# One graph-network kernel: first-product weights loaded in two halves, degrees in column halves behind the transposes, layer-two scores taken between the residuals

## The chip, the cores and the metric

The kernel runs on all eight cores of one Trainium2 chip, two graphs to a core and no exchange between cores. The time is the device time of the slowest core, in microseconds (us). The engines are named as in the profile: PE is the tensor engine (PEld its weight loads), DVE the vector engine, ACT the scalar engine, POOL the GpSimd engine, SP the engine that issues most of the transfers.

## What is computed

Cut from the reference; 16 graphs of 512 nodes with 256 features, so per core two graphs:

```python
# layer 0
Ah  = A + eye
dh  = rsqrt(sum(Ah, -1))
x   = layernorm(x + relu((dh[:,:,None]*Ah*dh[:,None,:]) @ x @ kernel + bias))
# layer 1
Xw  = x @ Wv + bv;  sj = Xw @ aw[:d];  si = Xw @ aw[d:]
al  = A * exp(leaky_relu(sj[:,None,:] + si[:,:,None] + ab, 0.2))
T   = al / (sum(al, -1) + 1e-12)
x   = layernorm(x + relu(x@Wk0 + T@x@Wk1 + T@T@x@Wk2 + sum(bk)))
```

## The kernel before, in words

Each engine has a program of its own, a list of calls in the order in which that engine runs them; semaphores join them. No planner sets the order: the lists are written out by hand, and an instruction whose semaphore is late holds up everything behind it on its engine. A graph's 512 rows are four blocks of 128 (`NB`), its 256 features two blocks of 128 (`FB`); `g` is the graph, `i` or `j` the row block, `f` the feature block.

Products that need full accuracy from the fast number format are made in three passes: each operand is split into a high part (a copy by ACT or DVE, names `..._hi`) and a low part (the difference, names `..._lo`), and hi by hi, hi by lo and lo by hi are summed in one of the eight banks of the accumulator memory (`bank[0..7]`, 512 columns each). The matrix products with the adjacency, the degree sums and the transposes run in plain 32-bit form; one such product with the adjacency or for the degrees is two passes on PE.

The steps, with the names that the change and the prediction touch:

- **Loads.** SP issues x transposed for graph 0 in two halves (`xt[0]`, L207), for graph 1 in one piece (L208), the adjacency of graph 0 in two halves of 512 KB (`load_at`, L204), then the rest. ACT issues the first weights `kern_raw` in one piece of 256 KB (L533) and the small `vectors` (L534), then loads the table of the exponential.
- **First product** (`xk_hi_hi`, `xk_hi_lo`, `xk_lo_hi`, L249 to L262): twelve groups of four matmuls after 14 warm-up matmuls (L388). `high_kern` (L522) splits the weights per feature block.
- **Degrees** of graph 0. DVE adds row blocks in pairs (`sum_pair`, L632, 512 columns wide; the second pair waits for the second half of the adjacency). PE multiplies each pair sum by ones into bank 4 (`degrees`, L270, two matmuls of 512 columns, L398 and L399), DVE picks the diagonals (`pick_degrees`, L627, four instructions), POOL takes the power -1/2 (`root_degrees`, L912, first one block and then three), ACT scales the first product by it (`scale_xk`, L449). Between `degrees` and `aggregate` PE has the four transposes of `unturn_x` (L279) and the twelve small products of `score_weights` (L289).
- **Aggregation** (`aggregate`, L304), per row block four products. `aggregate(0, 0)` starts product `j` when `scale_xk(0, j)` is done. On DVE follow `make_h0` (L643), `make_r0` (L653, the residual), and the layer norm: `row_stats` (L659), `moments` (L663), `add_eps` (L667, two row blocks at a time). POOL makes the root and the shift (`root` L923, `make_shift` L930), ACT applies them (`norm_x1`, L512).
- **Into layer 1.** PE turns x1 (`turn_x1`, L316), ACT and DVE split it (`high_x1t` L454, `low_x1t` L672), PE multiplies by the last weights (`x1_w2`), whose two extra columns are the scores. DVE copies these out (`take_score`, L677), ACT and DVE split the rest (`high_v2` L458, `low_v2` L681). PE makes `x1_w10` (four products for each graph), which ACT copies out (`take_u`, L462), and spreads the scores (`spread_targets`, L356); ACT makes `leaky` and `exps`.

Waits of PE on banks that are used again, among others: `turn_x1(1, i)` waits for `v2_lo_done[0]` of `i // 2 + 2` (L313) and for its `norm_x1`; `x1_w10(1, 0)` waits until all four `take_u(0, ...)` are done (L342). The order of PE there is `x1_w2(0, 0..3)`, `x1_w10(0, 0)`, `spread_targets(0)`, `turn_x1(1, 0)`, `turn_x1(1, 1)`, `x1_w10(0, 1)`, `turn_x1(1, 2)`, `turn_x1(1, 3)`, `x1_w10(0, 2)`, `x1_w10(0, 3)`, `x1_w2(1, 0..3)`, `x1_w10(1, 0)` (L417 to L430). The order of ACT after `norm_x1(1, 2)` and `norm_x1(1, 3)` is L559 to L573, with `take_u(0, 0)` first and `take_u(0, 3)` thirteenth.

Of the kernel before, what the change touches and what calls it, by code (L numbers as in the profile page):

```python
# [37 lines left out]
def graph_layers(nc, x, x_t, adj_t, kern, bias, w2, w1, w0, wv_t, small, bk, out):  # L38
# [8 lines left out]
    DEG_BANK = 4  # L47
# [9 lines left out]
    with ExitStack() as ctx:  # L57
# [71 lines left out]
        ld_kern = sem("ld_kern")  # L129
# [55 lines left out]
        def agg_ps(g, i):  # L185
            return bank[AGG_BANKS[g][i]][:, 0:F]

# [44 lines left out]
        def _(pe):  # L232
# [31 lines left out]
            def degrees(g, h, n):  # L264

                if g == 1:
                    pe.wait_ge(deg1_done[0], NB)
                pe.wait_ge(const_done, 5)
                pe.wait_ge(blocks_summed[g], h + 1 if g == 0 else 3)
                last = pe.matmul(bank[DEG_BANK][:, :], ones[:, :], block_sum[g][h], start=(h == 0),  # L270
                                 stop=(h == n - 1))
                if h == n - 1:
                    last.then_inc(deg_done[g], 1)
# [19 lines left out]
            def aggregate(g, i, first=0, end=NB):  # L293

                if g == 0 and i >= 2 and first == 0:
                    pe.wait_ge(*((score_w_taken, 2) if i == 2 else (r0_done[0], 1)))
                if g == 1:
                    pe.wait_ge(*((deg1_done[1], NB), (h0_done[0], 3), (r0_done[0], 2), (xkd_done[1], 1))[i])
                pe.wait_ge(loop_added[g], i + 1)
                for j in range(first, end):  # L300
                    if i == 0:
                        pe.wait_ge(xkd_done[g], j + 1)
                    left = diag[g][:, i, :] if j == i else at[g][:, j, rows(i)]
                    last = pe.matmul(agg_ps(g, i), left, xkd[g][:, j, :], start=(j == 0), stop=(j == NB - 1))  # L304
                if end == NB:
                    last.then_inc(agg_done[g], 1)
# [91 lines left out]
            degrees(0, 0, 2)  # L398
            degrees(0, 1, 2)  # L399
            unturn_x(0)  # L400
            unturn_x(1)
            score_weights()
# [3 lines left out]
            degrees(1, 0, 1)  # L406
# [37 lines left out]
        def _(act):  # L444
# [75 lines left out]
            def high_kern(f):  # L520
                act.wait_ge(ld_kern, 16)
                act.activation(kern_hi[:, f, :], kern_raw[:, f, :], ACT.Copy).then_inc(kern_hi_done, 1)  # L522
# [10 lines left out]
            act.dma_start(kern_raw[:, :, :], kern).then_inc(ld_kern, 16)  # L533
# [18 lines left out]
            high_x1t(0, 1)  # L552
            norm_x1(1, 0)
            norm_x1(1, 1)
            for i in range(NB):
                high_v2(0, i)
# [44 lines left out]
        def _(dve):  # L601
# [20 lines left out]
            def pick_degrees(g):  # L622

                dve.wait_ge(deg_done[g], 1)
                dve.wait_ge(const_done, 5)
                for i in range(NB):
                    dve.tensor_tensor_reduce(deg_terms[:, i, :], bank[DEG_BANK][:, rows(i)], ident[:, :], 1.0, 1.0,  # L627
                                             ALU.mult, ALU.add, deg1[g][:, i:i + 1]).then_inc(deg1_done[g], 1)

            def sum_pair(g, h):  # L630
                dve.wait_ge(ld_at[g][h], 16)
                dve.tensor_tensor(block_sum[g][h], at[g][:, 2 * h, :], at[g][:, 2 * h + 1, :], ALU.add)\  # L632
                   .then_inc(blocks_summed[g], 1)

# [133 lines left out]
            sum_pair(0, 1)  # L768
# [35 lines left out]
            low_x1t(0, 1)  # L804
            make_r0(1, 2)
            row_stats(0, 1, 2)
            make_h0(1, 3)
            make_r0(1, 3)
            moments(0, 1, 2)
            row_stats(0, 1, 3)  # L810
            moments(0, 1, 3)
            add_eps(0, 1, 2, 2)
            take_score(0, 0)
            take_score(0, 1)
            take_score(0, 2)
            take_score(0, 3)
            sum_score_bias()
            source_scores(0)
            for i in range(NB):
                low_v2(0, i)  # L820
# [87 lines left out]
        def _(pool):  # L908
# [67 lines left out]
            root_degrees(0, 0, 1)  # L976
            root_degrees(0, 1, 3)
# [84 lines left out]
```

## Time and profile before

| | us |
|---|---|
| median of 3 runs (lowest to highest) | 83.27 (82.75 to 83.87) |
| the profiled execution, its own time | 83.38 |
| its span, first to last instruction, slowest core (core 2) | 81.6 |
| spans of the eight cores | 80.2 to 81.6 |
| busy on core 2: PE / DVE / ACT / POOL | 72.9 / 57.4 / 40.6 / 35.0 |

The span is what the trace covers; the time of the execution has 1.8 us more around it. Times in rows are microseconds from the start of the core's span. A row of the timeline has start, duration (us), engine, line, operation, output and inputs with their shape, the count of merged instructions, and in brackets idle time before it with what ended it. Instructions of one engine overlap in part, so the sum of a merged group is not four times one of them. TensorE's granted clock is full (1.00, that is 2.4 GHz) in every stretch up to 78 us on core 2.

### The profile page before, as it was taken

The numbers are of one execution on the slowest core, as the hardware profiler recorded it, in microseconds if no ns is written. First come the engines' busy times: TensorE is split into PE (matmuls) and PEld (weight loads), VectorE is DVE, ScalarE is ACT, GpSimd is POOL, SyncE is SP. The second block draws the span as 40 slices with busy tenths as digits, with TensorE's granted clock in tenths as the row PEclk, the third lists the DMA queues.
The fourth block names the chain that finished last, engine by engine and source line by source line (L and its number), as shares of the span: only waits on it lengthen the run. The fifth ranks groups of instructions, "written<-read, shape, count | busy, mean of one in ns | idle before, by whom it ended". The sixth has DMA issues, their size and how long they took to land.

```text
span 81.6 us, 1444 instructions; the slowest of 8 cores (80.2 to 81.6 us)
## 1 busy us (share of the span) xinstructions
PE 72.9 (89%) x460; PEld 64.4 (79%) x460; DVE 57.4 (70%) x181; ACT 40.6 (50%) x83; POOL 35.0 (43%) x63
## 2 busy tenths in 40 slices
PE   2998997799999999999899999999999999999300
PEld 2877893578868888996788988799999999999200
DVE  2009571361979985998448399849999889999960
ACT  1505500043306935154999999999824330244310
POOL 4000052597009989844223330120900395875550
PEclk9999999999999999999999999999999999999995
DMA  0799999999990000000000000000000000000642
GB/s 15 238 148 310 271 259 95 356 213 201 358 358 17 4 0 0 0 0 0 0 0 16 0 0 0 0 0 0 8 0 0 0 0 0 4 8 0 257 163 94
DMA packets 3704, 6.92 MB, mean 85 GB/s; under 512 B 496, under 2 KB 1904, under 8 KB 3696
## 3 DMA queue, kind: packets, MB, share of 16 engines
q1 hardware_dynamic: 3408, 6.55, 28.5%
q10 hardware_dynamic: 288, 0.27, 1.1%
q8 instruction: 4, 0.07, 0.3%
q14 instruction: 4, 0.03, 0.1%
HBM read 5.77 MB, written 1.05 MB: 84 GB/s over the span
## 4 chain that ended last, share of the span: by engine, by line
PE 66%; DMA 14%; DVE 8%; POOL 2%; issue 2%; SPq 2%; POOLq 1%; ACT 1%; DVEq 0%; ACTq 0%
PE bank L304 17%; PE bank L236 15%; PE bank L238 15%; PE bank L237 15%; DMA at<-in_adj_t 14%; PE bank L270 3%; PE bank L316 2%; POOL dh L912 2%; DVE r L643 1%; SPq L207 1%; DVE r L653 1%; DVE y L632 1%; POOLq L57 1%; DVE v_lo L681 1%; DVE t_lo L672 1%
## 5 line engine op out<-in xcount | busy, mean ns | idle before, releaser
L937 POOL TENSOR_TENSOR u<-u,bias 128x256 f32<-128x256 f32 x8 | 6.5, 809 | 14.3 <-ACT u L462 14.2
L304 PE MATMUL bank<-u,at 128*128 128x256 f32 x48 | 11.8, 381 | 0.2 <-ACT u L449 0.2
L304 PEld LDWEIGHTS bank<-u,at 128*128 128x128 f32 x48 | 8.9, 190 | 1.7 <-ACT u L449 0.6
L923 POOL TENSOR_TENSOR rstd<-var_eps,minus_half 128x1 f32<-128x1 f32 (+1 forms) x12 | 7.3, 610 | 6.4 <-DVE var_eps L667 6.3
L918 POOL TENSOR_TENSOR r<-at,ident 128x128 f32<-128x128 f32 x8 | 4.9, 626 | 11.3 <-DMA at<-in_adj_t 11.3
L238 PE MATMUL bank<-r_hi,m_lo 128*128 128x256 f32 x32 | 9.1, 283 | 0.0
L237 PE MATMUL bank<-r_lo,m_hi 128*128 128x256 f32 x32 | 9.1, 283 | 0.0
L236 PE MATMUL bank<-r_hi,m_hi 128*128 128x256 f32 x32 | 9.0, 283 | 0.0
L236 PE MATMUL bank<-v_hi,m_hi 128*128 128x258 f32 x32 | 9.0, 283 | 0.0
L238 PE MATMUL bank<-v_hi,m_lo 128*128 128x258 f32 x32 | 9.0, 281 | 0.0
L237 PE MATMUL bank<-v_lo,m_hi 128*128 128x256 f32 x32 | 9.0, 280 | 0.0
L449 ACT ACTIVATE u<-bank,dh 128x256 f32<-128x256 f32 x8 | 3.2, 473 | 10.1 <-POOL dh L912 10.1
L692 DVE TENSOR_TENSOR at<-at,e_exp 128x512 f32<-128x512 f32 x8 | 5.5, 689 | 3.4 <-ACT e_exp L484 3.3
L507 ACT ACTIVATE y<-r,shift,rstd 128x256 f32<-128x256 f32 x6 | 3.4, 596 | 8.1 <-POOL shift L930 8.1
L659 DVE BATCH_NORM_STATS2 stats<-r 128x6 f32<-128x256 f32 x16 | 6.6, 424 | 0.1
L236 PE MATMUL bank<-w_hi,t_hi 128*128 128x512 f32 x16 | 6.6, 411 | 0.0
L512 ACT ACTIVATE x<-r,shift,rstd 128x256 f32<-128x256 f32 x8 | 4.4, 600 | 4.0 <-POOL shift L930 4.0
L237 PE MATMUL bank<-w_lo,t_hi 128*128 128x512 f32 x16 | 6.3, 396 | 0.0
L388 PE MATMUL bank<-warm_up 128*128 128x512 f32 x14 | 5.0, 530 | 1.4 <-DVE warm_up L753 1.4
L238 PE MATMUL bank<-w_hi,t_lo 128*128 128x512 f32 x16 | 6.3, 393 | 0.0
L696 DVE TENSOR_TENSOR m_lo<-at,m_hi 128x512 fp32r<-128x512 f32 x8 | 6.2, 803 | 0.1
L236 PEld LDWEIGHTS bank<-r_hi,m_hi 128*128 128x128 f32 x32 | 6.1, 192 | 0.0
(95 smaller groups left out, 200.8 us busy)
## 6 DMA issues: line engine op xcount, KB each, us to landing
at<-in_adj_t SPq DMA_DIRECT2D x4, 512.0 KB, 11.6
x<-in_x SPq DMA_DIRECT2D x3, 256.0 KB, 13.8
xt<-in_x_t SPq DMA_DIRECT2D x2, 256.0 KB, 5.6
xt<-in_x_t SPq DMA_DIRECT2D x1, 512.0 KB, 7.5
e_leaky<-in_w SPq DMA_DIRECT2D x2, 256.0 KB, 14.2
out<-y SPq DMA_DIRECT2D x1, 512.0 KB, 3.0
out<-y SPq DMA_DIRECT2D x4, 128.0 KB, 2.0
bk_rep<-in_bk SPq DMA_DIRECT2D x1, 384.0 KB, 11.8
```

The source lines that it names most:

```text
L236: pe.matmul(dst[:, 0:r_hi.shape[-1]], l_hi, r_hi, start=(start and n == 0), stop=False)
L237: pe.matmul(dst[:, 0:r_lo.shape[-1]], l_hi, r_lo, start=False, stop=False)
L238: last = pe.matmul(dst[:, 0:r_hi.shape[-1]], l_lo, r_hi, start=False, stop=(stop and n == len(terms) - 1))
L304: last = pe.matmul(agg_ps(g, i), left, xkd[g][:, j, :], start=(j == 0), stop=(j == NB - 1))
L388: pe.matmul(bank[WARM_UP_BANK][:, :], warm_up[:, 0:P], warm_up[:, :], start=True, stop=True)
L512: act.activation(x1[g][:, i, :], r0[g][:, i, :], ACT.Identity, scale=rstd[0][g][:, i:i + 1], bias=shift[0][g][:, i:i + 1]).then_inc(x1_don ...
L659: dve.bn_stats(stats[layer][g][:, i, :], src[:, i, :]).then_inc(stat_done[layer][g], 1)
L692: dve.tensor_tensor(at[g][:, j, :], at[g][:, j, :], e_exp[:, j, :], ALU.mult).then_inc(s_done[g], 1)
L696: dve.tensor_tensor(s_lo[g][:, j, :], at[g][:, j, :], s_hi[g][:, j, :].bitcast(F32), ALU.subtract)\
L918: pool.tensor_tensor(diag[g][:, j, :], at[g][:, j, rows(j)], ident[:, :], ALU.add)\
L923: pool.tensor_tensor(rstd[layer][g][:, i:i + n], var_eps[layer][g][:, i:i + n], minus_half[:, 0:n], ALU.pow).then_inc(rstd_done[layer][g], n)
L937: pool.tensor_tensor(u10[g][:, i, 1, :], u10[g][:, i, 1, :], bias1[:, :], ALU.add)\
```

## The change

- ACT issues the weights of the first product in two loads of 128 KB with a semaphore each; `high_kern(f)` waits for its own half.
- On PE `unturn_x(0)` and `unturn_x(1)` go ahead of the degrees of graph 0. These become four matmuls of 256 columns, by column half `c`, in banks 4 and 3; `pick_degrees(0)` starts on the first half (two row blocks) when that half is done. The second pair sum on DVE is made in column halves. POOL takes the roots of two and two blocks instead of one and three. `aggregate(0, 1)` waits for the four picks, since it uses bank 3.
- On DVE the four `take_score(0, ...)` and two of the `low_v2(0, ...)` move up among the residuals and statistics of graph 1, ahead of `moments(0, 1, 3)` and `add_eps(0, 1, 2, 2)`; on ACT `high_v2(0, 0)` moves ahead of `norm_x1(1, 0)`.

The diff, with the context cut:

```diff
     XK_BANKS = (0, 1, 6, 7)
-    DEG_BANK = 4
+    DEG_BANKS = ((4, 3), (4, 4))
     SCORE_W_BANK = 5
...
-        ld_kern = sem("ld_kern")
+        ld_kern = [sem(f"ld_kern_{f}") for f in range(FB)]
         ld_wv, ld_w2, ld_w10 = sem("ld_wv"), sem("ld_w2"), sem("ld_w10")
...
+        def deg_ps(g, i):
+            b = bank[DEG_BANKS[g][i // 2]]
+            return b[:, rows(i % 2 if g == 0 else i)]
         def x_ps(i):
...
-            def degrees(g, h, n):
-                if g == 1:
-                    pe.wait_ge(deg1_done[0], NB)
+            def degrees0(h, c):
                 pe.wait_ge(const_done, 5)
-                pe.wait_ge(blocks_summed[g], h + 1 if g == 0 else 3)
-                last = pe.matmul(bank[DEG_BANK][:, :], ones[:, :], block_sum[g][h], start=(h == 0),
-                                 stop=(h == n - 1))
-                if h == n - 1:
-                    last.then_inc(deg_done[g], 1)
+                pe.wait_ge(blocks_summed[0], 1 if h == 0 else 2 + c)
+                last = pe.matmul(bank[DEG_BANKS[0][c]][:, 0:F], ones[:, :], block_sum[0][h][:, columns(c)],
+                                 start=(h == 0), stop=(h == 1))
+                if h == 1:
+                    last.then_inc(deg_done[0], 1)
+            def degrees1():
+                pe.wait_ge(deg1_done[0], NB)
+                pe.wait_ge(blocks_summed[1], 3)
+                pe.matmul(bank[DEG_BANKS[1][0]][:, :], ones[:, :], block_sum[1][0], start=True, stop=True)\
+                  .then_inc(deg_done[1], 1)
...
-                if g == 0 and i >= 2 and first == 0:
-                    pe.wait_ge(*((score_w_taken, 2) if i == 2 else (r0_done[0], 1)))
+                if g == 0 and i >= 1 and first == 0:
+                    pe.wait_ge(*((deg1_done[0], NB), (score_w_taken, 2), (r0_done[0], 1))[i - 1])
                 if g == 1:
...
                 xk_lo_hi(g, f)
-            degrees(0, 0, 2)
-            degrees(0, 1, 2)
             unturn_x(0)
             unturn_x(1)
+            for h in range(2):
+                for c in range(2):
+                    degrees0(h, c)
             score_weights()
...
             aggregate(0, 2, 0, 2)
-            degrees(1, 0, 1)
+            degrees1()
             aggregate(0, 2, 2, NB)
...
             def high_kern(f):
-                act.wait_ge(ld_kern, 16)
+                act.wait_ge(ld_kern[f], 16)
                 act.activation(kern_hi[:, f, :], kern_raw[:, f, :], ACT.Copy).then_inc(kern_hi_done, 1)
...
-            act.dma_start(kern_raw[:, :, :], kern).then_inc(ld_kern, 16)
+            for f in range(FB):
+                act.dma_start(kern_raw[:, f, :], kern[:, f, :]).then_inc(ld_kern[f], 16)
             act.dma_start(vectors[:, :], small).then_inc(ld_vectors, 16)
...
             high_x1t(0, 1)
+            high_v2(0, 0)
             norm_x1(1, 0)
             norm_x1(1, 1)
-            for i in range(NB):
+            for i in range(1, NB):
                 high_v2(0, i)
...
-                dve.wait_ge(deg_done[g], 1)
                 dve.wait_ge(const_done, 5)
                 for i in range(NB):
-                    dve.tensor_tensor_reduce(deg_terms[:, i, :], bank[DEG_BANK][:, rows(i)], ident[:, :], 1.0, 1.0,
+                    if i % 2 == 0:
+                        dve.wait_ge(deg_done[g], 1 + (i // 2 if g == 0 else 0))
+                    dve.tensor_tensor_reduce(deg_terms[:, i, :], deg_ps(g, i), ident[:, :], 1.0, 1.0,
                                              ALU.mult, ALU.add, deg1[g][:, i:i + 1]).then_inc(deg1_done[g], 1)
...
                    .then_inc(blocks_summed[g], 1)
+            def sum_pair_columns(c):
+                dve.wait_ge(ld_at[0][1], 16)
+                dve.tensor_tensor(block_sum[0][1][:, columns(c)], at[0][:, 2, columns(c)], at[0][:, 3, columns(c)],
+                                  ALU.add).then_inc(blocks_summed[0], 1)
...
             sum_pair(0, 0)
-            sum_pair(0, 1)
+            sum_pair_columns(0)
+            sum_pair_columns(1)
             pick_degrees(0)
...
             low_x1t(0, 1)
+            take_score(0, 0)
             make_r0(1, 2)
             row_stats(0, 1, 2)
+            take_score(0, 1)
             make_h0(1, 3)
             make_r0(1, 3)
+            take_score(0, 2)
             moments(0, 1, 2)
             row_stats(0, 1, 3)
+            take_score(0, 3)
+            low_v2(0, 0)
+            low_v2(0, 1)
             moments(0, 1, 3)
             add_eps(0, 1, 2, 2)
-            take_score(0, 0)
-            take_score(0, 1)
-            take_score(0, 2)
-            take_score(0, 3)
             sum_score_bias()
             source_scores(0)
-            for i in range(NB):
-                low_v2(0, i)
+            low_v2(0, 2)
+            low_v2(0, 3)
             low_x1t(1, 0)
...
                 add_loop(0, j)
-            root_degrees(0, 0, 1)
-            root_degrees(0, 1, 3)
+            root_degrees(0, 0, 2)
+            root_degrees(0, 2, 2)
             for j in range(NB):
...
             root_degrees(1, 0, 2)
```

## Rows read from the trace of the kernel before

**Rows 1.** Spans and mean granted clock of the cores, the two slowest.
```profile
core 1: 81.1 us, clock 0.989
core 2: 81.6 us, clock 0.990
```

**Rows 2.** Windows of core 2: stretch, length, busy us per engine, PEclk, DMA share, GB/s.
```profile
19.00:34.00 15.00, 15.00 (x73) 12.69 (x73) 11.76 (x38) 6.46 (x13) 10.05 (x15) 1.00 0.36 122
34.00:48.00 14.00, 13.57 (x88) 11.97 (x88) 9.71 (x32) 11.33 (x25) 5.68 (x11) 1.00 0.01 2
```

**Rows 3.** Timeline of core 2, first product, degrees and start of the aggregation.
```profile
6.71 0.71 PE L249 MATMUL bank<-kern_hi,t_hi 128*128 128x256 f32 x4 [0.23 <-ACT kern_hi L522]
7.04 0.76 DVE L619 TENSOR_TENSOR kern_lo<-kern_raw,kern_hi 128x256 fp32r<-128x256 f32 x2
...
13.93 0.69 DVE L632 TENSOR_TENSOR y<-at 128x512 f32<-128x512 f32 x1 [2.21 <-DMA at<-in_adj_t]
...
14.77 1.10 PE L270 MATMUL bank<-y,ones 128*128 128x512 f32 x2 [0.97 <-DVE y L632]
...
15.70 0.60 PE L279 MATMUL bank<-ident,xt 128*128 128x128 f32 x4
...
15.90 0.29 DVE L627 CUSTOM_DVE_ANT_0 deg_terms<-bank,ident 128x128 f32<-128x128 f32 x1 [1.28 <-PE bank L270]
...
16.12 0.28 DVE L627 CUSTOM_DVE_ANT_0 deg_terms<-bank,ident 128x128 f32<-128x128 f32 x1
16.14 0.95 PE L289 MATMUL bank<-vectors,e_exp 128*128 128x2 f32 x8
...
18.49 1.99 PE L304 MATMUL bank<-u,at 128*128 128x256 f32 x8 [0.20 <-ACT u L449]
```

**Rows 4.** The chain that ended last, on core 1: start, duration, what.
```profile
1.64 8.23 DMA xt<-in_x_t
...
13.65 1.73 PE bank L270 x4
...
15.84 0.56 POOL dh L912
...
17.46 0.48 ACT u L449
...
17.99 4.15 PE bank L304 x18
```

**Rows 5.** Timeline of core 2, PE from the spread of the scores on.
```profile
38.09 0.60 PE L356 MATMUL bank<-ident,score 128*128 128x128 f32 x4
39.11 0.66 PE L316 MATMUL bank<-ident,x 128*128 128x128 f32 x4 [0.42 <-DVE v_lo L681]
...
41.00 0.60 PE L316 MATMUL bank<-ident,x 128*128 128x128 f32 x4
...
47.12 0.40 PE L236 MATMUL bank<-w_hi,t_hi 128*128 128x512 f32 x1
```

**Rows 6.** Timeline of core 2, DVE at the end of the residuals of graph 1.
```profile
37.51 0.17 DVE L667 TENSOR_SCALAR var_eps<-mean_var 128x2 f32<-128x2 f32 x1
37.59 0.35 DVE L677 COPY score<-bank 128x2 f32<-128x2 f32 x4
...
38.31 1.41 DVE L681 TENSOR_TENSOR v_lo<-bank,v_hi 128x256 fp32r<-128x256 f32 x4
...
45.16 0.16 DVE L677 COPY score<-bank 128x2 f32<-128x2 f32 x1 [0.20 <-PE bank L238]
```

**Rows 7.** Timeline of core 2, POOL and ACT from the last root of layer 0 on.
```profile
37.83 0.71 POOL L923 TENSOR_TENSOR rstd<-var_eps,minus_half 128x2 f32<-128x2 f32 x1 [2.04 <-DVE var_eps L667]
...
38.93 1.09 ACT L512 ACTIVATE x<-r,shift,rstd 128x256 f32<-128x256 f32 x2
39.93 0.57 ACT L462 ACTIVATE u<-bank 128x512 f32<-128x512 f32 x1
...
46.15 0.65 ACT L462 ACTIVATE u<-bank 128x512 f32<-128x512 f32 x1
```

## The prediction

> **What bounds the kernel now.** The first view to read is that of the cores, since the slowest counts: core 2 with a span of 81.6 us, core 1 close behind with 81.1 [rows 1]. Then the windows: from 34 to 48 us PE is busy 13.57 of 14.00 us, and 15.00 of 15 in the window before [rows 2], so PE is full once the aggregation runs. What can be won is the way to the first aggregation, and the 0.43 us missing in that window. For the first, the reader takes the timeline of core 2 and the chain of core 1, for the second the timelines of PE, DVE, POOL and ACT.
>
> On core 2 PE waits 0.97 us for the second pair sum, which starts when the adjacency has landed (13.93) and takes 0.69 [rows 3]. On core 1 nothing is waited for there: PE goes from the first product straight into the four passes of the degrees, 1.73 us from 13.65, and the chain before that leads to the load of xt for graph 1 [rows 4]. The chains of the other six cores also run through the four passes without a wait. So there are two kinds of core, with different gains.
>
> **Weights in two loads: nothing on the two slowest cores.** On core 2 the first group of matmuls waits 0.23 us for the high part of the weights [rows 3]. An earlier half could save at most that there, and the adjacency load (13.93) takes it back, as does xt of graph 1 on core 1 [rows 4]: the bytes ahead of these are the same. Below nothing: one more issue on ACT's queue pushes the `vectors` load and the table load back by one issue; both are wanted only microseconds later. I take 0, ends 0.2 faster and 0.2 slower (the size of that wait).
>
> **Degrees, a core that waits for nothing (core 1).** The four transposes, 0.44 us (15.70 to 16.14 [rows 3]), now come first. The passes are the same 1.73 us in sum, eight of half the width. The first column half is complete after the transposes and three of four matmuls, 0.44 + 3 x 0.43 = 1.73 us, so just where all of it was complete before. POOL starts one pick later (15.90 to 16.12, 0.22 [rows 3]) and takes two blocks in about 0.71 [rows 7] where one took 0.56 [rows 4]. From the root's start at 15.84, with 0.48 for ACT [rows 4] and 0.2 for two hand-overs between engines (17.46 + 0.48 to 17.99 is 0.05, the slowest below 0.15): 15.84 + 0.22 + 0.71 + 0.48 + 0.2 = 17.45 for the first product of the aggregation, which takes about 0.45, so the second starts at 17.9. Before, it started at 17.99 after the root of three blocks [rows 4]. The other two blocks come off POOL 0.8 later, in time for the third product. Gain 0.1; ends 0 and 0.3. The score products still end before 17.4, so the transposes cost nothing by moving. POOL's loop additions for graph 1, queued behind the roots, move by under 0.2 and are not late.
>
> **Degrees, a core that waits for the adjacency (core 2).** PE now spends the wait on the transposes. A half of the pair sum takes about 0.38 (0.76 for two of that width [rows 3]): ready at 14.31, PE at 14.46 (0.15 to release, from 14.62 to 14.77 [rows 3]), complete 0.43 and a tail of 0.24 (1.10 less 2 x 0.43) later at 15.13, where it was 15.87. Two picks take 0.51, the root 0.71, ACT 0.48, four hand-overs some 0.1 each: first product at 17.23, second at 17.7, where it was 18.49 [rows 3]: gain 0.8. The second half follows 0.4 later and hides behind the first; so does the new wait of `aggregate(0, 1)` for the picks, over 2 us early. The least I allow is 0.4, the most 1.1.
>
> **Scores between residuals: one stall goes, another comes.** PE's stall is at `turn_x1(1, 0)`: the score transposes end issuing at about 38.53, and it starts at 39.11, released by the second `low_v2` [rows 5]. With two `low_v2` moved up (they begin about where `add_eps` stood, at 37.4, and take 0.35 each, so 38.15), PE goes on at 38.53: 0.58 us won at this place.
>
> But DVE does this in front of `add_eps(0, 1, 2, 2)`, and behind that hangs a chain: `add_eps` at 37.51 [rows 6], POOL's root at 37.83, ACT's `norm_x1(1, 2)` at 38.93, `take_u(0, 0)` at 39.93, `take_u(0, 3)` 46.15 to 46.80 [rows 7]. Twelve starts lie between 39.93 and 46.15, one every 0.52 us where one takes 0.57 to 0.65, and none has idle time before it: ACT is full there, and what comes late stays late. New in front of `add_eps`: four copies (0.35 as a pack) and two low parts (2 x 0.35, of 1.41 for four) [rows 6], 1.05 us as averages. The averages hold each pack's tail, which overlaps with the next instruction, and the new ones partly fill a wait of DVE for its own last statistics; I take 0.85, nearer to the averages than to the lowest. Lowest: the two low parts alone, 0.7. Highest: every copy at the price of a lone one, 0.16 [rows 6], 4 x 0.16 + 0.70 = 1.34.
>
> Then the pair of `norm_x1(1, 2)` and `norm_x1(1, 3)` starts at 39.78 and ends at 40.87. PE reaches `turn_x1(1, 2)` at about 40.4 (41.00 before [rows 5], less 0.58) and waits for these two, 0.3 to 0.5 in all, so 0.1 to 0.3 of the 0.58 is left. And `take_u(0, 3)` ends at 46.80 + 0.85 = 47.65. `x1_w10(1, 0)` waits for it and started at 47.12 [rows 5], 0.3 behind it. It now starts at 47.65 + 0.15 = 47.8: 0.7 later than before, whatever PE had won. Queued behind it on PE are all products to the end, and PE has no idle time there to give back. So this part costs every core 0.7, between 0.5 and 1.2 by the bounds above. If ACT's lateness had cover, the part would gain up to 0.58.
>
> The price of the copies is where a rule speaks against the change. The rows show 0.35 for four in a pack and 0.16 for one alone [rows 6]. The Trainium skill ("Perfetto Trace Analysis", section "Optimizing Scalar/DVE Operations") gives some 125 ns of overhead for each DVE instruction on accumulator memory and advises grouping. By its figure, as an estimate, four scattered copies are 0.5, the part costs 1.0 and the time is 83.8; no row here has them scattered.
>
> **Sum.** Core 1: 81.1 - 0.1 + 0.7 = 81.7. Core 2: 81.6 - 0.8 + 0.7 = 81.5. Core 1 is now the slowest, 0.1 above core 2 before: 83.38 + 0.1 = 83.5 for the profiled execution, which stands 0.1 above the median of the runs (83.27). I predict 83.5 us.
>
> **Rivals.**
> - *ACT catches up, all gains stay.* If the chain behind `add_eps` has cover, PE keeps 0.58. Core 1: 81.1 - 0.1 - 0.58 = 80.4, core 2 80.2; 83.38 - 1.2 = 82.2. For it: ACT's first instruction there follows `add_eps` through POOL, idle for 2.04 us before the root [rows 7], so the chain is made of waits as much as of work. Against it: ACT's close starts from 39.93 on.
> - *The stall only moves to `turn_x1(1, 2)`.* PE loses again exactly what it won, and `take_u(0, 3)` is in time. Core 1: 81.0, core 2: 80.8; 83.38 - 0.6 = 82.8. For it: `x1_w10(1, 0)` has 0.3 of slack [rows 5, 7], and `add_eps` may be less late than I count. Against: it would have to be under 0.3 late, with two low parts of 0.33 or more in front.
> - *Slower: scattered copies at the lone price.* Place: DVE between `low_x1t(0, 1)` and `add_eps(0, 1, 2, 2)`. `add_eps` is 1.34 late, `x1_w10(1, 0)` starts at 46.80 + 1.34 + 0.15 = 48.3, 1.17 later. Core 1: 81.1 - 0.1 + 1.17 = 82.2; 83.38 + 0.6 = 84.0. It decides from about 0.12 us a copy. Against: four in a pack show 0.09.
> - *The column halves don't gain.* If the adjacency lands as late for both halves and the root of two blocks comes no earlier, core 2 keeps its start: 81.6 + 0.7 = 82.3, 84.1 us. Against: the wait of 0.97 is plain in the rows.
>
> **How the numbers follow.** Forecast 0.5; ACT catches up 0.12; stall moves 0.13; lone price 0.17; halves don't gain 0.08. Which core gets its loads last differs between executions (82.75 to 83.87), which adds some 0.4 either way. The range from 82.2 to 84.3 takes in all the cases and leaves out their outer halves of noise. About 2% is what a measurement of this kernel can tell from no change: 1.67 us, so below 81.6 or above 84.95. No case reaches either; for what I have not seen I keep 0.05 on each side and 0.90 within.
>
> **What would show it.** On a core with late adjacency, transposes ahead of the degrees and the aggregation 0.8 us earlier after the landing; elsewhere 0.1. No stall at `turn_x1(1, 0)`, a shorter one at `turn_x1(1, 2)` and `turn_x1(1, 3)`. `add_eps` to `norm_x1(1, 2)` still 1.4 us, ACT without idle time to `take_u(0, 3)`, and PE waiting for it at `x1_w10(1, 0)` by 0.5 us or more. I am wrong if PE enters `x1_w10(1, 0)` without a wait, or if the cores without a load wait get faster.

## The result, and the profile after

The changed kernel takes 85.19 us (median of four runs, 84.91 to 86.16) where the kernel before takes 83.48 (82.75 to 83.87). The ratio is 1.0236, with a 95% interval from 1.0122 to 1.035. The interval lies above 1, so the change is slower; whether by as much as 2% stays open. The forecast was 83.5, its range ended at 84.3. All ratios here are of executions in the faster of the chip's two states; of kernel 3 below too few of them were left for one.

The view of the cores shows that this is not the work of one core. The two slowest spans, after:

```profile
core 1: 83.4 us, clock 0.982
core 3: 83.6 us, clock 0.980
```

Core 1 stood at 81.1 before [rows 1]. On this core PE ends 62.13 us behind the last matmul of the first product before (75.78 less 13.65, from the single instructions) and 64.11 after (78.11 less 14.00): 1.98 us lost, where 0.6 was forecast for this core (0.7 less 0.1). The waits of PE on core 1 after, as engine, line, releaser, us in total, times, longest:

```profile
PE bank L313 <- ACT u L459: 0.6, 1, 0.6
PE bank L240 <- ACT u L472: 0.5, 1, 0.5
PE bank L240 <- DVE t_lo L690: 0.5, 1, 0.5
```

The first line is the wait for the first `scale_xk`. The second is the wait for `take_u(0, 3)` that the prediction named. The third is new: a product with W2 waits for the low part of x1, `low_x1t(0, 1)`. In the timeline of PE on core 1 (start, duration, what, idle time and its releaser):

```profile
36.36 0.39 PE L240 MATMUL bank<-w2s_hi,t_hi 128*128 128x258 f32 x1 [0.46 <-DVE t_lo L690]
...
39.30 0.60 PE L365 MATMUL bank<-ident,score 128*128 128x128 f32 x4
39.74 0.60 PE L325 MATMUL bank<-ident,x 128*128 128x128 f32 x4
...
41.64 0.90 PE L325 MATMUL bank<-ident,x 128*128 128x128 f32 x4
...
48.83 0.50 PE L240 MATMUL bank<-w_hi,t_hi 128*128 128x512 f32 x1 [0.54 <-ACT u L472]
```

`turn_x1(1, 0)` now follows the score transposes without a stall (39.30 to 39.74, 0.44; 1.02 before [rows 5]), and `x1_w10(1, 0)` waits 0.54. But PE had already lost more than a microsecond ahead of that. The reader finds the reason on DVE. First the kernel before, DVE on core 1 at the end of the aggregation of graph 0:

```profile
25.17 0.48 DVE L643 SCALAR_TENSOR_TENSOR r<-bank,dh,bias 128x256 f32<-128x256 f32 x1
25.69 0.43 DVE L653 SCALAR_TENSOR_TENSOR r<-r,x 128x256 f32<-128x256 f32 x1
26.03 0.48 DVE L643 SCALAR_TENSOR_TENSOR r<-bank,dh,bias 128x256 f32<-128x256 f32 x1
26.55 0.42 DVE L653 SCALAR_TENSOR_TENSOR r<-r,x 128x256 f32<-128x256 f32 x1
```

and POOL's `low_w2s` there:

```profile
26.63 1.48 POOL L952 TENSOR_TENSOR w2s_lo<-e_exp,w2s_hi 128x516 fp32r<-128x516 f32 x1
```

The same five instructions after, DVE and POOL:

```profile
25.69 0.48 DVE L661 SCALAR_TENSOR_TENSOR r<-bank,dh,bias 128x256 f32<-128x256 f32 x1
26.21 0.42 DVE L671 SCALAR_TENSOR_TENSOR r<-r,x 128x256 f32<-128x256 f32 x1
26.71 0.48 DVE L661 SCALAR_TENSOR_TENSOR r<-bank,dh,bias 128x256 f32<-128x256 f32 x1
27.23 1.47 DVE L671 SCALAR_TENSOR_TENSOR r<-r,x 128x256 f32<-128x256 f32 x1
```

```profile
27.14 1.27 POOL L973 TENSOR_TENSOR w2s_lo<-e_exp,w2s_hi 128x516 fp32r<-128x516 f32 x1
```

The four DVE rows are `make_h0(0, 2)`, `make_r0(0, 2)`, `make_h0(0, 3)` and `make_r0(0, 3)`. Before, `make_r0(0, 3)` starts 0.08 us ahead of `low_w2s` and takes 0.42; POOL's instruction is the one drawn out, to 1.48. After, POOL starts 0.09 ahead; its instruction takes 1.27 and DVE's 1.47, 1.05 more. The order turned because `make_h0(0, 3)` starts 0.50 behind `make_r0(0, 2)` where it was 0.34. All eight cores show this. The chain of waits of core 1, after (start, duration, what), calls the gap "issue", time in which nothing that the profile shows is waited for:

```profile
25.69 0.49 DVE r L661
26.24 0.47 issue
26.71 0.49 DVE r L661
27.23 1.47 DVE r L671
```

So there are three questions: what the long `make_r0(0, 3)` costs, where the gap of 0.47 comes from, and what the scores part costs by itself.

### The profile page after: what moved, and what is told of

The parts are those of the page before. It is cut to its first block, busy times and chain, and to the rows that moved or that the text cites. A ratio compares the mean times of both kernels' runs of the same rounds, so it can differ in the third digit from the quotient of the medians.

```text
span 83.6 us, 1457 instructions; the slowest of 8 cores (82.6 to 83.6 us)
## 1 busy us (share of the span) xinstructions
PE 73.9 (88%) x464; PEld 65.9 (79%) x464; DVE 59.3 (71%) x182; ACT 40.8 (49%) x83; POOL 35.0 (42%) x63
## 3 DMA queue, kind: packets, MB, share of 16 engines
HBM read 5.77 MB, written 1.05 MB: 82 GB/s over the span
## 4 chain that ended last, share of the span: by engine, by line
PE 47%; DVE 15%; ACT 12%; DMA 10%; issue 6%; POOL 4%; SPq 1%; POOLq 1%; DVEq 0%; ACTq 0%
PE bank L240 12%; PE bank L242 11%; PE bank L241 11%; DMA xt<-in_x_t 10%; PE bank L313 5%; DVE r L671 3%; ACT u L472 3%; DVE stats L677 3%; POOL rstd L944 2%; ACT x L522 2%; ACT e_leaky L484 2%; ACT t_hi L464 2%; DVE r L661 2%; DVE deg_terms L640 2%; PE bank L272 2%
```

## Experiments

The table gives, for all kernels, medians over the eight cores, worked out from the starts of single instructions. A: first `turn_x1(0, 0)` to the first W2 product. B: from there to the score transposes of graph 0. C: from there to `turn_x1(1, 0)`. D: score transposes of graph 0 to PE's end. E: `add_eps(0, 1, 2, 2)` to PE's end. r0: duration of `make_r0(0, 3)` on core 1. Ratio to the kernel before, with its interval.

| kernel | A | B | C | D | E | r0 | ratio |
|---|---|---|---|---|---|---|---|
| before | 4.14 | 4.46 | 1.03 | 38.20 | 38.77 | 0.42 | 1 |
| after | 4.73 | 5.18 | 0.43 | 38.81 | 38.64 | 1.47 | 1.0236 (1.0122 to 1.035) |
| 1 scores part alone | 4.14 | 4.46 | 0.44 | 38.78 | 38.64 | 0.43 | 1.0085 (1.0039 to 1.0132) |
| 2 degrees part alone | 4.74 | 5.18 | 1.03 | 38.20 | 38.77 | 1.48 | 1.0172 (1.0077 to 1.0266) |
| 3 after, `low_w2s` waits | 4.14 | 4.72 | 0.44 | 38.80 | 38.63 | 0.42 | none |
| 4 before, memset ahead of `make_h0(0, 3)` | 4.64 | 5.19 | 1.03 | 38.19 | 38.77 | 1.48 | 1.026 (1.0155 to 1.0366) |
| 5 after, waits of picks as before | 4.62 | 5.18 | 0.43 | 38.79 | 38.61 | 1.47 | 1.0208 (1.016 to 1.0256) |
| 6 as 5, `take_u(0, 3)` early | 4.63 | 5.18 | 0.43 | 38.81 | 38.63 | 1.49 | 1.0218 (1.0159 to 1.0277) |
| 7 as 1, `take_u(0, 3)` early | 4.14 | 4.46 | 0.44 | 38.77 | 38.63 | 0.42 | 1.0072 (1.0026 to 1.0119) |
| 8 before, waits of picks swapped | 4.14 | 4.58 | 1.02 | 38.19 | 38.77 | 0.42 | 1.0005 (0.9961 to 1.0048) |
| 9 before, one wait more | 4.14 | 4.46 | 1.03 | 38.19 | 38.77 | 0.42 | 1.0045 (1.0003 to 1.0087) |
| 10 after, one memset later | 4.14 | 4.56 | 0.44 | 38.80 | 38.62 | 0.42 | 1.0128 (1.0063 to 1.0194) |
| 11 split load alone | 4.14 | 4.47 | 1.02 | 38.19 | 38.77 | 0.42 | 1.0041 (1.0 to 1.0081) |
| 12 as 10, scores as before | 4.14 | 4.56 | 1.03 | 38.20 | 38.77 | 0.42 | 1.0027 (0.9984 to 1.007) |
| 13 before, one memset more | 4.63 | 5.18 | 1.03 | 38.20 | 38.78 | 1.48 | 1.0121 (1.0077 to 1.0164) |
| 14 after, two memsets more | 4.14 | 4.57 | 0.43 | 38.83 | 38.64 | 0.42 | 1.0078 (1.0029 to 1.0127) |
| 15 as 7, `take_score` early | 4.14 | 4.46 | 0.43 | 38.79 | 38.64 | 0.42 | 1.0064 (1.0022 to 1.0106) |
| 16 all mendings | 4.14 | 4.46 | 0.44 | 38.81 | 38.65 | 0.42 | 1.0045 (1.0 to 1.009) |
| 17 `add_eps` ahead of the copies | 4.14 | 4.47 | 1.82 | 38.98 | 39.57 | 0.42 | 1.0134 (1.0072 to 1.0195) |
| 18 `add_eps` behind three copies | 4.14 | 4.47 | 0.49 | 38.20 | 38.66 | 0.42 | 0.9984 (0.9934 to 1.0034) |

For kernel 3 its trace stands alone. Loads land at other times in each execution and move all of PE with them, so the columns tell kernels apart better than the ratio does.

### Which part brings which loss, and whether `low_w2s` is the cause (1 to 4)

**1.** The scores part of the change alone, on the kernel before (the edits of `take_score`, `low_v2`, `high_v2` as in the diff of the change).

> The scores part alone, on the kernel before. Theory (two separate losses: about 1.2 us in which DVE's make_r0(0,3) is blocked behind POOL's low_w2s, set off by the degrees part, and about 0.6 us from the scores part through ACT): make_r0(0,3) takes its 0.42 us and low_w2s starts behind it, PE's stall at turn_x1(1,0) is gone, PE waits about 0.5 us for take_u(0,3) at x1_w10(1,0), and the time is 0.6 us above the kernel before, 84.1 beside 83.5 (ratio 1.005 to 1.010). Rival (the scores part makes the whole loss, as it also moves high_v2(0,0) ahead of norm_x1(1,0) on ACT): 85.0 or more, ratio over 1.015. Rival (ACT would have caught up without the other loss): no wait at x1_w10(1,0) and 82.9 or less.

**2.** The degrees part alone: the edits of `degrees`, `sum_pair_columns`, `pick_degrees` and `root_degrees`.

> The degrees part alone (halves, transposes ahead, roots of two), with the weights in one load and the scores as before. Theory: make_h0(0,3) starts 0.50 us behind make_r0(0,2) where it was 0.34, low_w2s starts first, make_r0(0,3) takes 1.47 us, turning of x1 to the first W2 product is 4.7 us and not 4.15, the products up to the spread of the scores 4.9 to 5.2 and not 4.46, the time 0.9 to 1.3 us above the kernel before (84.4 to 84.8). Rival (the collision needs the scores part or the split load too): make_r0(0,3) 0.42 us, time 83.2 to 83.6.

**3.** The changed kernel with one wait more.

```
             def low_w2s():
                 pool.wait_ge(w2s_hi_done, 1)
+                pool.wait_ge(h0_done[0], NB)
```

> The changed kernel with one wait more: POOL's low_w2s waits until make_h0(0,3) is done, so that DVE's make_r0(0,3) starts first. Theory (who starts first of the two holds the other off): make_r0(0,3) back to 0.42 us, low_w2s about 1.48, the stages back to 4.15 and 4.46 us, PE still waits 0.5 to 0.7 us for take_u(0,3) at x1_w10(1,0); 83.9 to 84.2 us where the changed kernel has 85.2. Rival (the long make_r0(0,3) is a result of PE or memory traffic at that place and not of low_w2s): it stays at 1.47 and the time at 85.2. Rival (the lost microsecond was hidden behind ACT's chain anyway): make_r0(0,3) short and the time still 85.0 or more.

**4.** The kernel before with a small DVE instruction ahead of `make_h0(0, 3)`.

```
+            dve.memset(deg_terms[:, 0, :], 0.0)
             make_h0(0, 3)
```

> The kernel before with one small DVE instruction more (a memset of 128 elements a partition of a scratch tile) ahead of make_h0(0,3), so that make_r0(0,3) comes some 0.1 to 0.2 us later. Theory (a lead of 0.09 us decides): low_w2s now starts first, make_r0(0,3) takes about 1.47 us, and the kernel loses 0.9 to 1.3 us for an instruction of 0.1: 84.4 to 84.8 where it has 83.5. Rival (the block comes with something else of the change): make_r0(0,3) 0.42 us, and 83.5 to 83.7 us.

In the columns all four went as the first theory says, but for B in 3; the time of 4, with a median of 85.1 us, came out above the 84.4 to 84.8 expected. The losses are separate: A and B are longer in 2 and untouched in 1, D is longer in 1 and untouched in 2. The pair is the cause of what the changed kernel loses in A and of most of what it loses in B: with the wait of 3, `make_r0(0, 3)` is back at 0.42, A at 4.14, and B at 4.72 (0.26 of B stays, since DVE is still late by the gap and by 0.1 in the picks). In 4 a memset of 0.17 us costs the kernel before 1.2 us of A and B, with nothing of the change in it. The memset delays `make_h0(0, 3)` and also moves it one place back in DVE's stream, which is enough by itself, as 13 shows below; so 4 shows that the collision needs nothing of the change, and not that a delay of 0.1 us makes it. Its DVE rows on core 1 from the memset on; `make_r0(0, 2)` starts at 25.71, and `make_h0(0, 3)` again 0.50 behind it:

```profile
26.12 0.17 DVE L786 MEMSET deg_terms<- 128x128 f32 x1
26.21 0.48 DVE L643 SCALAR_TENSOR_TENSOR r<-bank,dh,bias 128x256 f32<-128x256 f32 x1
26.73 1.48 DVE L653 SCALAR_TENSOR_TENSOR r<-r,x 128x256 f32<-128x256 f32 x1
```

### Where the gap comes from (5, 8 to 10, 13, 14)

The first theory of the gap was the order of two waits: in `pick_degrees` the change waits for the constants first and for the degrees second, and DVE then starts its first pick of graph 1 some 0.1 us later behind PE. **5** gives the changed kernel the old order, **8** gives the kernel before the new one.

```
# 5
-                dve.wait_ge(const_done, 5)
                 ...
-                    if i % 2 == 0:
-                        dve.wait_ge(deg_done[g], 1 + (i // 2 if g == 0 else 0))
+                dve.wait_ge(deg_done[g], 1)
+                dve.wait_ge(const_done, 5)
                 ...
+                    if g == 0 and i == 2:
+                        dve.wait_ge(deg_done[g], 2)
# 8
-                dve.wait_ge(deg_done[g], 1)
                 dve.wait_ge(const_done, 5)
+                dve.wait_ge(deg_done[g], 1)
```

> The changed kernel with the two waits of pick_degrees in the order of before (degrees first, constants second, and no second wait for graph 1). Theory (in the changed kernel DVE takes its first pick of graph 1 0.10 us later behind PE, because the wait for the degrees is now an instruction of its own; from that make_h0(0,3) finds its sum ready and starts 0.50 behind make_r0(0,2), and low_w2s gets ahead of make_r0(0,3)): first pick 0.20 us behind PE's end of the degrees as before, make_h0(0,3) 0.34 behind make_r0(0,2), make_r0(0,3) 0.42 us, PE's stages 4.15 and 4.46 us as before; only the scores part's 0.6 is left, 84.0 to 84.3 us. Rival (the number of DVE instructions or the halves themselves shift make_h0(0,3)): 0.50 and 1.47 us stay, 85.0 or more.

> The kernel before with nothing but the two waits of pick_degrees swapped (constants first, degrees second), as many instructions as before. Theory (the order of the two waits makes DVE 0.10 us late behind PE, and that flips the pair): first pick 0.31 us behind PE's end of the degrees, make_h0(0,3) 0.50 behind make_r0(0,2), make_r0(0,3) 1.47 us, 1.2 to 1.4 us slower than before (84.8 to 85.1, ratio 1.014 to 1.018). Rival (the count of instructions or the split of the degrees does it): make_r0(0,3) 0.42 us and no more than 0.1 to 0.2 us slower.

That theory fell twice: `make_r0(0, 3)` stays at 1.47 in 5 and at 0.42 in 8. All that the order does is 0.12 of B in 8 (4.58) and 0.11 of A in 5 (4.62). What the kernels with the gap share is that `make_h0(0, 3)` stands one place further back in DVE's stream: 57 DVE records lie ahead of `make_r0(0, 2)` in the changed kernel, 56 before. The sum of the second pair of blocks is two instructions there. So the second theory is the position. **9** adds a wait to the kernel before, **10** takes one of the first memsets of the changed kernel from the start to a later place.

```
# 9
             sum_pair(0, 1)
+            dve.wait_ge(ld_at[0][0], 16)
             pick_degrees(0)
# 10
                 for g in range(GRAPHS):
                     dve.memset(v2_hi[g][:, :, F:F + 1].bitcast(F32), 1.0)
-                    dve.memset(v2_hi[g][:, :, F + 1:NE].bitcast(F32), 0.0)
+                dve.memset(v2_hi[0][:, :, F + 1:NE].bitcast(F32), 0.0)
 ...
             make_h0(1, 1)
+            dve.memset(v2_hi[1][:, :, F + 1:NE].bitcast(F32), 0.0)
```

> The kernel before with one DVE wait more, on a load that has long landed, far ahead of the place in question. Theory (DVE's queue hands out nothing for some 0.5 us at one position of its instruction stream; in the kernel before this falls behind the start of make_h0(0,3) and is hidden, one instruction more and it falls in front of it): make_h0(0,3) 0.50 us behind make_r0(0,2), low_w2s ahead of make_r0(0,3), which takes 1.47 us; 1.2 to 1.4 us slower for one wait that waits for nothing, 84.7 to 85.0 us, ratio 1.013 to 1.018. Rival (the gap belongs to the degrees part, its halves, banks or order): make_r0(0,3) 0.42 us and the time of before.

> The changed kernel with one of DVE's five memsets at the start (the zeros of v2_hi of graph 1) moved behind make_h0(1,1), so that make_h0(0,3) stands at the position in DVE's stream that it had before. Theory: make_h0(0,3) 0.34 us behind make_r0(0,2), make_r0(0,3) 0.42 us, stages of PE back to 4.15 and 4.46 us (or some 0.1 more, as the first pick of graph 1 is still 0.1 late), PE waits 0.5 us for take_u(0,3); 1.2 to 1.3 us below the changed kernel, 83.9 to 84.2 us, ratio to before 1.006 to 1.010. Rival: 0.50, 1.47 and 85.0 us or more.

9 told nothing: its trace has the same 56 records, so the wait added no instruction that the trace records. 10 is as expected in the trace: 0.34, 0.42, A 4.14; its ratio of 1.0128 is above the 1.006 to 1.010 expected, which its interval takes in. To be sure that it is the count and not the memset, **13** adds one instruction to the kernel before, which must hurt, and **14** adds two to the changed kernel, which must help. The memset of the zeros for graph 1 is cut into pieces, the elements are the same.

```
# 13
+                dve.memset(v2_hi[1][:, 0:1, F + 1:NE].bitcast(F32), 0.0)
+                dve.memset(v2_hi[1][:, 1:NB, F + 1:NE].bitcast(F32), 0.0)
# 14
+                dve.memset(v2_hi[1][:, 0:1, F + 1:NE].bitcast(F32), 0.0)
+                dve.memset(v2_hi[1][:, 1:2, F + 1:NE].bitcast(F32), 0.0)
+                dve.memset(v2_hi[1][:, 2:NB, F + 1:NE].bitcast(F32), 0.0)
```

> The kernel before with one DVE instruction more at its very start (one memset of the start cut in two, the same elements). Theory (DVE's stream stands still for some 0.5 us ahead of one position, and an instruction more puts make_h0(0,3) there): make_h0(0,3) 0.50 us behind make_r0(0,2), make_r0(0,3) 1.47 us, stages of PE 4.7 and 4.9 us where they are 4.15 and 4.46, 84.5 to 85.0 us, ratio 1.012 to 1.018. Rival (it belongs to the degrees part or to what stands next to make_h0(0,3)): 0.34, 0.42, and the time of before.

> The changed kernel with two DVE instructions more at its very start (one memset cut in three). Theory (position): the stop now falls two instructions earlier, ahead of make_r0(0,2), which waits for make_h0(0,2) anyway, so it is hidden again: make_h0(0,3) 0.34 us behind make_r0(0,2), make_r0(0,3) 0.42 us, 83.9 to 84.5 us, 0.7 to 1.3 below the changed kernel. Rival (more instructions, more delay; or another reason): 0.50 or more and 1.47 us, 85.0 us or more.

DVE of 13 on core 1, from `make_r0(0, 2)` on:

```profile
24.73 0.42 DVE L653 SCALAR_TENSOR_TENSOR r<-r,x 128x256 f32<-128x256 f32 x1
25.23 0.48 DVE L643 SCALAR_TENSOR_TENSOR r<-bank,dh,bias 128x256 f32<-128x256 f32 x1
25.75 1.48 DVE L653 SCALAR_TENSOR_TENSOR r<-r,x 128x256 f32<-128x256 f32 x1
```

and of 14, with two instructions more than the changed kernel:

```profile
25.86 0.43 DVE L671 SCALAR_TENSOR_TENSOR r<-r,x 128x256 f32<-128x256 f32 x1
26.21 0.48 DVE L661 SCALAR_TENSOR_TENSOR r<-bank,dh,bias 128x256 f32<-128x256 f32 x1
26.72 0.42 DVE L671 SCALAR_TENSOR_TENSOR r<-r,x 128x256 f32<-128x256 f32 x1
```

One more hurts and two more than that help: 0.50 and 1.48 in 13, 0.35 and 0.42 in 14. The position is shown. DVE's own records of its waits say more: the wait ahead of `make_r0(0, 3)` starts 0.54 us behind `make_r0(0, 2)` in the kernel before and in the changed one alike (core 1), and 0.15 behind it in 14. So the stop comes at the same time in the first two; in the kernel before `make_h0(0, 3)` has started ahead of its end (0.34), in the changed kernel it comes behind it (0.50). What causes the stop is only argued: the view of DMA has an instruction queue, and one of its packets goes out right behind this place. For the changed kernel, core 1, between 27.3 and 27.5 us (packets, MB, share):

```profile
q14 instruction: 1, 0.01, 13.2%
```

and for 14, core 1, between 26.4 and 26.6:

```profile
q14 instruction: 1, 0.01, 16.6%
```

In the records this packet starts 1.15 us behind `make_r0(0, 2)` in the changed kernel on core 1, 1.18 in the kernel before and 0.65 in 14: two instructions more bring it half a microsecond forward, as they bring forward the wait, and the one instruction between the kernel before and the changed one moves neither. That fits a stop of DVE's queue at the end of a block of instructions; that the packet is DVE's is not shown.

### Whether the scores part can keep its gain (6, 7, 15 to 18)

**7** (on the scores part alone) and **6** (on kernel 5) take away the wait that the prediction named, by an earlier `take_u(0, 3)` on ACT.

```
             take_u(0, 2)
+            take_u(0, 3)
             leaky(0, 3)
             exps(0, 2)
-            take_u(0, 3)
```

> The kernel before with the scores part and take_u(0,3) ahead of leaky(0,3) and exps(0,2), without the degrees part and without the split load. Theory: as in the run above, no wait at x1_w10(1,0); 1.2 us below the scores part alone (84.2 beside 83.7 there) where PE lost 0.62: 82.9 to 83.2 us, ratio to before 0.990 to 0.995. Rival (a new wait): ratio 1.000 or more.

> The kernel of the run above with take_u(0,3) ahead of leaky(0,3) and exps(0,2) on ACT. Theory (the scores part loses only because take_u(0,3) ends behind a chain of full ACT work that starts later): no wait of PE at x1_w10(1,0), score transposes of graph 0 to those of graph 1 10.45 us where the changed kernel has 11.03, the 0.58 won at turn_x1(1,0) is kept: 0.6 below the run above and 0.6 below before, 82.9 to 83.2 us. Rival (another wait takes its place, for the low parts of x1 or for exps(0,2) in the products with s): the time stays at that of the run above, with a wait of 0.4 or more at another place of PE.

The base of 6 still had the collision, so only its D and E count. The wait is gone in both, and D is still 38.77 and 38.81. PE's new wait in 7 on core 1 is for the low part of s:

```profile
PE bank L236 <- DVE m_lo L697: 0.3, 1, 0.3
```

**15** and **16** take that wait's supposed cause away: the copies of graph 1 no longer stand behind `make_s(0, 2)` on DVE. 16 is the whole change with the mendings of 5, 10, 7 and 15.

```
             make_s(0, 1)
-            take_score(1, 0)
+            for i in range(NB):
+                take_score(1, i)
+            source_scores(1)
             make_s(0, 2)
-            for i in range(1, NB):
-                take_score(1, i)
-            source_scores(1)
             make_s(0, 3)
```

> The kernel before with the scores part, take_u(0,3) ahead of leaky(0,3) and exps(0,2) on ACT, and on DVE take_score(1,1..3) and source_scores(1) ahead of make_s(0,2), so that these no longer stand behind a wait for exps(0,2). Theory (PE's loss in the run with take_u early came from DVE's low parts of s, 0.5 late): that wait of PE falls from 0.3 to 0.1 or less, spread of graph 1 to PE's end 27.8 to 27.9 us where it was 28.34, and 82.9 to 83.2 us, ratio 0.993 to 0.998. Rival (DVE and ACT are full to the end of s, whatever the order): 28.2 or more and ratio 1.003 or more.

> The whole change with all four mendings: waits of pick_degrees in their old order, one memset later, take_u(0,3) early, take_score(1,1..3) ahead of make_s(0,2). Theory (the three losses are separate and add): no collision, no wait at x1_w10(1,0), PE from the end of the first product to its end 61.6 to 61.9 us where before has 62.1 and the changed kernel 64.1: 82.9 to 83.2 us, ratio 0.993 to 0.998. Rival: as for the run before, 83.7 us or more.

My theory fell: PE goes faster to the score transposes of graph 1 (10.21 us from those of graph 0; 10.45 before, 11.00 in 1) and then waits longer for s, in 15 on core 1:

```profile
PE bank L236 <- DVE m_lo L697: 0.5, 1, 0.5
```

D is 38.79. Column E gives the reason: in all kernels with the scores part as the change has it, PE's end follows `add_eps(0, 1, 2, 2)` by the same 38.61 to 38.65 us, whatever the order behind it and wherever PE waits. ACT's own records show why: from `norm_x1(1, 2)`, 1.42 us behind `add_eps`, ACT has no gap over 0.02 us for 18 us, and its last high part of s for graph 0 starts 12.26 to 12.28 behind `add_eps` on core 1 of before, 1, 7, 15 and after alike. With the scores as before, E is 38.77, some 0.14 more: of PE's stall of 0.58 at `turn_x1(1, 0)` at most that was a loss of its own, and the rest lay beside ACT's chain.

If that is so, the loss is how late `add_eps` comes. **17** and **18** move the two `low_v2` up, behind `add_eps`, and `high_v2(0, 0)` on ACT as the change does; 17 leaves all copies behind it too, 18 has three copies in front.

```
# 17
             moments(0, 1, 3)
             add_eps(0, 1, 2, 2)
             ...
             take_score(0, 3)
+            low_v2(0, 0)
+            low_v2(0, 1)
             sum_score_bias()
# 18: the order of the change, but
             row_stats(0, 1, 3)
+            moments(0, 1, 3)
+            add_eps(0, 1, 2, 2)
             take_score(0, 3)
             low_v2(0, 0)
             low_v2(0, 1)
-            moments(0, 1, 3)
-            add_eps(0, 1, 2, 2)
```

> The kernel before with add_eps(0,1,2,2) in its old place, the four copies behind it, then low_v2(0,0) and low_v2(0,1) ahead of the bias of the scores (and high_v2(0,0) early on ACT). Theory (the end hangs on add_eps, not on PE's stall): the stall at turn_x1(1,0) is mostly gone (spread of graph 0 to turn_x1(1,0) 0.45 to 0.65 us where it was 1.03), add_eps 0.58 ahead of the spread as before, its way to PE's end 38.6 to 38.8 us, the end 0 to 0.15 earlier: 83.2 to 83.5 us, ratio 0.997 to 1.001. Rival (PE's stall was a loss of its own): way from add_eps to PE's end 38.2 to 38.4, 82.9 to 83.1 us.

> As the run before, but three of the copies stand between the residuals in front of add_eps. Theory: add_eps 0.15 to 0.3 us later (0.30 to 0.43 ahead of the spread), its way to PE's end 38.6 to 38.7, so spread to PE's end 38.25 to 38.35 us where before has 38.20 and the change 38.8; 83.5 to 83.7 us, ratio 1.000 to 1.003. Rival (the loss comes with the early low_v2 or high_v2 themselves): spread to PE's end 38.7 or more, ratio 1.007.

18 settles it: PE's stall is gone (C 0.49), `add_eps` is 0.12 later against the score transposes, E is 38.66, and D is 38.20 as before (38.25 to 38.35 was expected, 38.7 or more by the rival): no loss and no gain, with the early `low_v2` and `high_v2(0, 0)` in it. 17 missed by an edit of mine: `high_v2(0, 0)` stands early on ACT and waits for the first copy, which is late again, and `norm_x1(1, 0)` waits behind it. On core 1:

```profile
36.96 0.39 ACT L458 ACTIVATE v_hi<-bank 128x256 fp32r<-128x256 f32 x1 [4.87 <-DVE score L678]
```

So C is 1.82 there, and ACT's full stretch starts later too. 17 speaks neither for nor against.

### The rest (11, 12)

**11** is the split load alone, **12** the changed kernel as in 10 with the scores as before.

> The kernel before with the weights in two loads and nothing else. Theory (no load that ends last is moved, the bytes are the same): 83.2 to 83.7 us, ratio 0.998 to 1.002. Rival (the first half lets PE start earlier and this lasts): 0.2 us less. Rival (one issue more on ACT's queue pushes the table load and the first conversions back): 0.2 us more.

> The changed kernel without its scores part (scores as before), with the memset moved as in the second run of this call: the degrees part and the split load, without the collision and without the loss through ACT. Theory: the stages of before from the aggregation on, the way from the first product to the fourth pass of the aggregation 4.9 us on all cores that wait for no load (4.88 before), less on a core where the adjacency is late; 83.0 to 83.6 us, ratio 0.994 to 1.002. Rival (the degrees part loses by itself): ratio 1.005 or more.

Both end where they should, within their intervals: neither part wins or loses anything that these runs can tell. No version was faster than the kernel before; 18 and 12 equal it.

## Why the prediction was wrong

- **Split load: 0, ends 0.2 either way.** 11 has the same columns, and its interval of 1.0 to 1.0081 takes in 0 and 0.2 us; a loss of up to 0.7 is not ruled out by it.
- **Degrees, a core that waits for nothing: gain 0.1, ends 0 and 0.3. This step failed.** On the way to the aggregation the gain did not come: from the end of the first product to the end of the aggregation's fourth pass core 1 takes 4.88 us before and 4.94 after, 0.06 more where 0.1 less was forecast. But the part cost 1.3 us further down, 0.6 in A and 0.7 in B (kernel 2). I followed the chain to the first products and then took the rest as shifted, "PE is full once the aggregation runs". I costed `sum_pair_columns` by its time and not as one more instruction on DVE, and did not look at what DVE and POOL do at the same moment: in the trace of before `make_r0(0, 3)` leads `low_w2s` by 0.08 us, and what it costs when POOL leads is in no row of that trace, but that the two nearly start together is.
- **Degrees, a core that waits for the adjacency: gain 0.8, least 0.4.** No core of the profiled execution waited long enough. Core 5 of kernel 14 did. Its timeline:

```profile
15.28 1.05 DVE L650 TENSOR_TENSOR y<-at 128x256 f32<-128x256 f32 x2 [0.55 <-DMA at<-in_adj_t]
...
18.81 0.67 PE L313 MATMUL bank<-u,r 128*128 128x256 f32 x2 [0.43 <-ACT u L459]
...
19.31 1.46 PE L313 MATMUL bank<-u,at 128*128 128x256 f32 x6
```

  From the landing (15.28) to the second product 4.03 us, where it was 4.56 (13.93 to 18.49 [rows 3]): gain 0.5, on one core of one execution. Right in kind, too large in size.
- **Scores: `add_eps` 0.85 late, PE 0.7 late.** The mechanism was right: `add_eps` moved by 0.76 against the score transposes (from 0.58 ahead to 0.18 behind), PE waits 0.5 for `take_u(0, 3)` on all eight cores, and D grew by 0.61 where 0.7 was forecast. It was thought of too narrowly: the wait is one place of a chain that holds to the end.
- **The rivals.** ACT did not catch up. The stall moved in part: `turn_x1(1, 2)` and `turn_x1(1, 3)` take 0.90 us in the rows after and 0.60 before [rows 5], so 0.3 of what PE had won went again there, the least that the prediction had for this wait (0.3 to 0.5); but `take_u(0, 3)` was not in time, as that rival had it. The copies are cheap when scattered. DVE on core 1 after:

```profile
38.01 0.15 DVE L695 COPY score<-bank 128x2 f32<-128x2 f32 x1
38.08 0.17 DVE L681 BATCH_NORM_AGGREGATE mean_var<-stats 128x2 f32<-128x6 f32 x1
...
38.48 0.14 DVE L695 COPY score<-bank 128x2 f32<-128x2 f32 x1
38.54 0.74 DVE L699 TENSOR_TENSOR v_lo<-bank,v_hi 128x256 fp32r<-128x256 f32 x2
```

  A copy of 0.15 pushes the next instruction back by 0.06 to 0.07. The 0.16 of the rival is no price, and neither are the 125 ns that the Trainium skill gives ("Perfetto Trace Analysis", "Optimizing Scalar/DVE Operations"); the measurement decides.
- **The sum.** On core 1: 0.06 to the aggregation, 0.59 in A, 0.72 in B and 0.61 in D give the 1.98 found. Of these only the last was forecast. The collision was in no rival.

## What to carry to other kernels

Before costing an edit, look at each pair of DVE and POOL instructions that start within 0.1 us of each other, and ask what it costs if the other one leads; count added instructions as positions in a queue, not only as time. Look for an engine that has no gaps for a long stretch behind some instruction: the time can hang on when that instruction starts, and a stall of another engine beside it is then worth little (here at most 0.14 of 0.58 us). When a change loses more than its parts should, hold one stage after another against the trace of before; the first stage that is longer without an edit in it is where to look.

## What the runs showed of the hardware

- `make_r0(0, 3)` (both inputs are tiles in SBUF, not banks) and `low_w2s` hold each other off by order of start: 0.42 and 1.48 us when DVE leads by 0.08, 1.47 and 1.27 when POOL leads by 0.09. The Trainium skill says this ("SBUF — State Buffer", "Who interferes with whom": "Issue order, not op shape, decides who blocks."), and the runs agree. Two `row_stats`, with one input each, took 0.74 us beside `low_w2s` in the kernel before (core 1, from 26.89) and the same 0.74 in 13 with POOL idle (from 27.15).
- DVE's stream stops at one position for up to 0.47 us. Whether that costs nothing or, through the pair above, 1.2 us hangs on which instruction stands there. The Trainium skill ("Runtime: NRT & Kernel Launch", "Instruction fetch mechanics") calls the price of passing a block of instructions mostly hidden; if this stop is one, it is hidden in the kernel before and not in the changed one.
